# A ternary FFN in a two-layer decoder: up half out of PSUM through ScalarE, product, scaling and rounding on GpSimd

**Profile.** The page is one execution under the profiler, slowest core; times in us unless marked ns, Lnnn a source line. Parts: engine busy times, 40 slices in busy tenths (PEclk is TensorE's granted clock), DMA queues, the critical chain, the costliest instruction groups (busy, mean ns, idle before and its releaser), DMA issues. The chain is left out here.

```text
span 3053.3 us, 43198 instructions
## 1 busy us (share of the span) xinstructions
PE 2419.4 (79%) x15968; PEld 1411.3 (46%) x16030; DVE 1938.6 (63%) x4585; ACT 1444.2 (47%) x3177; POOL 732.4 (24%) x1088
## 2 busy tenths in 40 slices
PE   4897879868789677788778877868888688978767
PEld 2444435435455343444445544534555355545445
DVE  2655576586475778556866477657646575667667
ACT  2465434335433343243565566645655465756411
POOL 0010012000021002210033322334434353435322
PEclk8998889989899887888999889888979799999889
DMA  6253322102411112211212211121122211210000
GB/s 172 60 121 84 88 77 50 32 23 63 112 27 39 44 36 73 62 31 42 39 36 43 45 44 42 28 65 24 30 48 46 68 33 30 42 51 8 26 29 14
DMA packets 95375, 154.74 MB, mean 51 GB/s; under 512 B 12062, under 2 KB 79782, under 8 KB 88542
## 3 DMA queue, kind: packets, MB, share of 16 engines
q1 hardware_dynamic: 87358, 120.85, 17.6%
q0 software_dynamic: 7808, 31.13, 3.3%
HBM read 102.92 MB, written 49.02 MB: 50 GB/s over the span
## 5 line engine op out<-in xcount | busy, mean ns | idle before, releaser
L1697 ACT ACTIVATE prob<-bank 128x512 f32<-128x512 f32 (+3 forms) x768 | 346.2, 494 | 390.9 <-PE bank L839 198.4
L1275 DVE TENSOR_REDUCE row_max<-bank 128x1 f32<-128x512 f32 (+3 forms) x768 | 385.6, 550 | 199.8 <-PE bank L822 175.1
L1736 ACT ACTIVATE prob<-prob 128x512 f32<-128x512 f32 (+3 forms) x768 | 367.2, 523 | 136.2 <-DVE prob L1326 134.6
L819 PE MATMUL bank<-SK,SQ 102*128 102x512 bf16 (+3 forms) x768 | 246.1, 358 | 96.9 <-DMA SK<-const_ones_rows 40.3
L907 PE MATMUL bank<-SQ,SK 96*128 96x512 bf16 (+3 forms) x768 | 216.3, 353 | 110.5 <-DVE arena L1583 52.4
L1942 POOL TENSOR_TENSOR prob<-prob,Y 128x128 f32<-128x128 f32 x512 | 231.5, 475 | 266.3 <-ACT prob L1736 264.3
L839 PE MATMUL bank<-SQ,SK 105*128 105x512 bf16 (+3 forms) x768 | 249.5, 357 | 51.3 <-DVE row_max L1275 18.6
L1025 PE MATMUL bank<-arena 128*128 128x385 f32 (+2 forms) x640 | 256.7, 529 | 30.8 <-DMA arena<-VO_dram 18.1
L1326 DVE TENSOR_SCALAR prob<-bank 128x512 int32<-128x512 int32 (+3 forms) x384 | 202.4, 550 | 118.1 <-PE bank L907 116.1
L1053 PE MATMUL bank<-arena 128*128 128x256 f32 (+1 forms) x960 | 259.6, 398 | 3.4 <-DVE arena L1420 1.4
L1631 ACT ACTIVATE arena<-bank 128x256 f32<-128x256 f32 (+5 forms) x260 | 131.9, 510 | 201.8 <-PE bank L756 72.9
(11 more groups left out here) (203 smaller groups left out, 4603.8 us busy)
## 6 DMA issues: line engine op xcount, KB each, us to landing
qk_dram<-qk_parts SPq DMA_DIRECT2D x128, 192.0 KB, 2.8
SQ<-qk_dram SPq DMA_DIRECT2D x32, 384.0 KB
SK<-qk_dram SPq DMA_DIRECT2D x32, 384.0 KB
SQ<-qk_dram SPq DMA_DIRECT2D x32, 256.0 KB
SK<-qk_dram SPq DMA_DIRECT2D x32, 256.0 KB
A_dram<-arena SPq DMA_DIRECT2D x48, 154.0 KB
VO_dram<-arena SPq DMA_DIRECT2D x48, 154.0 KB
arena<-fp_gu_dram POOLq DMA_DIRECT2D x4, 1408.0 KB, 7.1
```

Of the source, the lines that this page charges most:

```text
L819: mm = e.matmul(bank[:, 0:width], SQ[s][0:MAX_ROW, h, t * P:(t + 1) * P], SK[s][0:MAX_ROW, h, k0:k0 + width], start=True, stop=True)
L1275: e.reduce_max(row_max[:, h, t, half:half + 1], bank[:, 0:max_width(t, half)], AX.X).then_inc(vector_emptied, 1)
L1697: e.activation(prob[number % NPROB][:, 0:width], bank[:, 0:width], ACT.Exp).then_inc(scalar_emptied, 1)
L1736: e.activation(pr, pr, ACT.Square, bias=EPS_POW / 2, scale=0.5).then_inc(squared, 1)
```

**Starting point.**

- time, median of 3 (lowest to highest): 3061.58 us (3059.11 to 3064.3)
- profiled execution: time, span: 3054.64 us, 3053.3 us
- granted TensorE clock, mean: 0.896 of full speed
- PE busy: 2419.4 us (79%)
- VectorE (DVE) busy: 1938.6 us (63%)
- ScalarE (ACT) busy: 1444.2 us (47%)
- GpSimd (POOL) busy: 732.4 us (24%)
- the up half's product on VectorE, L1496: 64 instructions, 644.6 to 1877.5 us

**Computes.**

```
def _act_quant(x):
    scale = 127.0 / jnp.clip(jnp.max(jnp.abs(x), axis=-1, keepdims=True), 1e-05)
    xq = jnp.clip(jnp.round(x * scale), -128.0, 127.0) / scale
    return x + jax.lax.stop_gradient(xq - x)

def _bitlinear(x, w):
    return jnp.einsum('bsi,oi->bso', _act_quant(x), _weight_quant(w))
gate = jax.nn.silu(_bitlinear(x, w_gate))      # 256 -> 1024
up = _bitlinear(x, w_up)                       # 256 -> 1024
return _bitlinear(gate * up, w_down)           # 1024 -> 256
```

**Patch.** ScalarE copies each half of the up product from PSUM to a new SBUF buffer `b_uv`, with the token's scale; GpSimd multiplies it into `b_hid`. VectorE keeps the maximum and the reciprocal of the quantisation; GpSimd does the two passes over 1024 columns that scale, round and clip. In the order of steps `b_quant` of a tile now comes after `b_hT` of the tile before it instead of ahead of it. Three semaphores are added.

```diff
--- before.py
+++ after.py
@@ -321,14 +321,14 @@
         elif stage in (2, 3):
             yield ("b_gate", b, t, stage - 2), 560
             yield ("b_up", b, t, stage - 2), 560
-            if stage == 3:
-                yield ("b_quant", b, t), 0
         elif stage == 4:
             yield ("b_hT", b, t), 750
+        elif stage == 5:
+            yield ("b_quant", b, t), 0
         else:
             yield ("b_down", b, t), 1100
     yield ("b_begin", b), START_COST
-    yield from staged(NT, ((0, 0), (2, 2), (3, 2), (4, 3), (1, 1), (5, 3)), pieces)
+    yield from staged(NT, ((0, 0), (2, 2), (3, 2), (4, 3), (5, 2), (1, 1), (6, 3)), pieces)
 
 
 def ffn1_steps(b):
@@ -398,7 +398,7 @@
     "x_out", "b_T", "b_gate", "b_up", "b_hT", "b_down", "f_T", "f_gate", "f_up", "f_hT", "f_down"))
 EMPTIED_BY_ACT = frozenset((
     "xnT", "gate", "values", "exp", "yT", "diag_decay", "ctxT", "fold_kv", "fold_A", "fold_V", "fp4w_T", "x_T", "x_pT",
-    "b_T", "b_hT", "f_T", "f_hT"))
+    "b_T", "b_up", "b_hT", "f_T", "f_hT"))
 RING = 6
 NPROB = 12
 
@@ -557,8 +557,8 @@
                                    ([2, XHEADS[l]], F32)))
         TERN = FF0 * C // P
         tern_raw, tern_tmp, tern_bf, tern_s = carve(([3, TERN], F32), ([TERN], F32), ([TERN], BF16), ([8], F32))
-        b_xqf, b_xq, b_xT, b_sig, b_hid, b_gu, b_dn, b_hq, b_hT, b_sc = carve(
-            ([C], F32), ([2, C], BF16), ([2, CC, P], BF16), ([FF0], F32), ([2, FF0], F32), ([2, CC, FF0], BF16),
+        b_xqf, b_xq, b_xT, b_sig, b_uv, b_hid, b_gu, b_dn, b_hq, b_hT, b_sc = carve(
+            ([C], F32), ([2, C], BF16), ([2, CC, P], BF16), ([FF0], F32), ([FF0], F32), ([2, FF0], F32), ([2, CC, FF0], BF16),
             ([FF0 // P, C], BF16), ([2, FF0], BF16), ([FF0 // P, P], BF16), ([4, 8], F32))
         w4_raw, w4_q, w4_t1, w4_t2, w4_amax, w4_T = carve(
             ([2, FF1], F32), ([2, FF1], F32), ([2, FF1], F32), ([FF1], F32), ([2, 2, FF1 // BLK], F32), ([2, HALF], F32))
@@ -603,6 +603,7 @@
         tern_made, tern_stored = sem("tern_made"), sem("tern_stored")
         b_xq_made, b_scales_made, b_tanh_made, b_hq_made = (
             sem("b_xq_made"), sem("b_scales_made"), sem("b_tanh_made"), sem("b_hq_made"))
+        b_hid_made, b_hid_scales, b_hid_rounded = sem("b_hid_made"), sem("b_hid_scales"), sem("b_hid_rounded")
         w4_here, w4_stored = [sem(f"w4_here{i}") for i in range(2)], [sem(f"w4_stored{i}") for i in range(2)]
         w4_inverted, w4_scaled, w4_rounded, w4_made = (
             sem("w4_inverted"), sem("w4_scaled"), sem("w4_rounded"), sem("w4_made"))
@@ -1487,22 +1488,16 @@
                 e.scalar_tensor_tensor(b_hid[:, t % 2, cols], b_sig[:, cols], 1.0, bank[:, :], ALU.add,
                                        ALU.mult).then_inc(vector_emptied, 1)
 
-            def b_up(b, t, half):
-                bank = bank_of("b_up", b, t, half)
-                cols = slice(half * HALF, (half + 1) * HALF)
-                go.wait_ge(*full("b_up", b, t, half))
-                go.wait_ge(*empty("b_gate", b, t, half))
-                go.wait_ge(b_scales_made, nth["b_norm", b, t] + 1)
-                e.scalar_tensor_tensor(b_hid[:, t % 2, cols], bank[:, :], b_sc[:, t % 4, 3:4], b_hid[:, t % 2, cols],
-                                       ALU.mult, ALU.mult).then_inc(vector_emptied, 1)
-
             def b_quant(b, t):
                 si = b_sc[:, t % 4]
-                go.wait_ge(*empty("b_up", b, t, 0))
-                go.wait_ge(*empty("b_up", b, t, 1))
-                if t >= 2:
-                    go.wait_ge(*full("b_hT", b, t - 2))
-                quantised(b_hid[:, t % 2], b_hid[:, t % 2], b_hq[:, t % 2], si).then_inc(b_hq_made, 1)
+                go.wait_ge(b_hid_made, 2 * (nth["b_quant", b, t] + 1))
+                note(e.tensor_reduce(si[:, 0:1], b_hid[:, t % 2], op=ALU.max, axis=AX.X, apply_absolute_value=True))
+                after()
+                note(e.tensor_scalar(si[:, 0:1], si[:, 0:1], 1e-5, None, ALU.max))
+                after()
+                note(e.reciprocal(si[:, 1:2], si[:, 0:1]))
+                after()
+                e.tensor_scalar(si[:, 1:2], si[:, 1:2], 127.0, None, ALU.mult).then_inc(b_hid_scales, 1)
                 note(e.tensor_scalar(si[:, 5:6], si[:, 0:1], tern_scale[:, 2:3], 1.0 / 127.0, ALU.mult, ALU.mult))
 
             def b_down(b, t):
@@ -1617,7 +1612,7 @@
                   "proj": proj, "power": power, "near": near_, "far": far_, "tern_sum": tern_sum,
                   "tern_scale": tern_scale_, "tern_cut": tern_cut, "x_begin": x_begin, "x_norm": x_norm,
                   "x_score": x_score, "x_scale": x_scale, "x_out": x_out, "b_begin": b_begin, "b_norm": b_norm,
-                  "b_gate": b_gate, "b_up": b_up, "b_quant": b_quant, "b_down": b_down, "fp4w_load": fp4w_load,
+                  "b_gate": b_gate, "b_quant": b_quant, "b_down": b_down, "fp4w_load": fp4w_load,
                   "fp4w_scale": fp4w_scale, "fp4w_round": fp4w_round, "f_begin": f_begin, "f_norm": f_norm,
                   "f_round": f_round, "f_gate": f_gate, "f_up": f_up, "f_hscale": f_hscale, "f_hround": f_hround,
                   "f_down": f_down})
@@ -1846,6 +1841,15 @@
                 e.activation(b_sig[:, half * HALF:(half + 1) * HALF], bank[:, :], ACT.Tanh,
                              scale=b_sc[:, t % 4, 2:3]).then_inc(b_tanh_made, 1)
 
+            def b_up(b, t, half):
+                bank = bank_of("b_up", b, t, half)
+                cols = slice(half * HALF, (half + 1) * HALF)
+                number = nth["b_up", b, t, half]
+                go.wait_ge(*full("b_up", b, t, half))
+                if number >= 2:
+                    go.wait_ge(b_hid_made, number - 1)
+                e.activation(b_uv[:, cols], bank[:, :], ACT.Copy, scale=b_sc[:, t % 4, 3:4]).then_inc(scalar_emptied, 1)
+
             def b_hT_(b, t):
                 bank = bank_of("b_hT", b, t)
                 go.wait_ge(*full("b_hT", b, t))
@@ -1887,7 +1891,7 @@
             walk({"xnT": xnT_, "qk": qk, "cut": cut, "gate": gate, "values": values, "decays": decays_, "exp": exp,
                   "out": out_, "yT": yT_, "diag_decay": diag_decay, "power": power, "square": square,
                   "out_both": out_both, "ctxT": ctxT, "fold_kv": fold_kv, "fold_A": fold_A, "fold_V": fold_V,
-                  "fp4w_T": fp4w_T, "x_T": x_T, "x_exp": x_exp, "x_pT": x_pT, "b_T": b_T, "b_gate": b_gate,
+                  "fp4w_T": fp4w_T, "x_T": x_T, "x_exp": x_exp, "x_pT": x_pT, "b_T": b_T, "b_gate": b_gate, "b_up": b_up,
                   "b_hT": b_hT_, "f_T": f_T, "f_gate": f_gate, "f_hT": f_hT_})
 
 
@@ -1982,6 +1986,22 @@
                 load(b_gu, tern_dram[0:2].rearrange("a p (c n) -> p a c n", c=CC))
                 load(b_dn, tern_dram[2].rearrange("p (k n) -> p k n", n=C))
 
+            def b_up(b, t, half):
+                cols = slice(half * HALF, (half + 1) * HALF)
+                go.wait_ge(*empty("b_gate", b, t, half))
+                go.wait_ge(*empty("b_up", b, t, half))
+                e.tensor_tensor(b_hid[:, t % 2, cols], b_hid[:, t % 2, cols], b_uv[:, cols],
+                                ALU.mult).then_inc(b_hid_made, 1)
+
+            def b_quant(b, t):
+                number, hid = nth["b_quant", b, t], b_hid[:, t % 2]
+                go.wait_ge(b_hid_scales, number + 1)
+                e.tensor_scalar(hid, hid, b_sc[:, t % 4, 1:2], ROUND, ALU.mult, ALU.add).then_inc(b_hid_rounded, 1)
+                go.wait_ge(b_hid_rounded, number + 1)
+                if t >= 2:
+                    go.wait_ge(*full("b_hT", b, t - 2))
+                e.tensor_scalar(b_hq[:, t % 2], hid, ROUND, 127.0, ALU.subtract, ALU.min).then_inc(b_hq_made, 1)
+
             def fp4_scaled(dst, src, n, amax, which):
                 nb = n // BLK
                 return e.tensor_tensor(dst.rearrange("p (k d) -> p k d", d=BLK), src.rearrange("p (k d) -> p k d", d=BLK),
@@ -2032,8 +2052,8 @@
 
             begin()
             walk({"cut": cut, "v_decayed": v_decayed_, "square": square, "fold_begin": fold_begin, "x_begin": x_begin,
-                  "x_norm": x_norm, "x_scale": x_scale, "b_begin": b_begin, "fp4w_scale": fp4w_scale,
-                  "fp4w_round": fp4w_round, "f_begin": f_begin, "f_norm": f_norm, "f_round": f_round,
+                  "x_norm": x_norm, "x_scale": x_scale, "b_begin": b_begin, "b_up": b_up, "b_quant": b_quant,
+                  "fp4w_scale": fp4w_scale, "fp4w_round": fp4w_round, "f_begin": f_begin, "f_norm": f_norm, "f_round": f_round,
                   "f_hscale": f_hscale, "f_hround": f_hround})
```

**Forecast.** VectorE was taken to set the pace where the change acts, with TensorE getting its banks back at VectorE's rate; savings of 11, 11, 6 and 7 us, 35 us off 3061.6, gave 3027 us, range 3003 to 3056.

**Effect.** The kernel now needs 0.96% more time.

The changed kernel took 3090.18 us (median of 4, 3086.62 to 3094.29), the kernel before 3061.31 us beside it. The ratio is 1.0096, 95% interval 1.0082 to 1.0109: slower by 29 us. The profiled execution's span is 3087.5 us against 3053.3, and the mean granted clock 0.886 against 0.896.

The account below looks back on a forecast made before the run.

Parts of the forecast that it names:

- VectorE is nearly full where the FFN runs, and 94 us of its work goes away: FFN's first stretch: VectorE busy 38.3 and 34.4 of 40 us; the change takes 2.94 us a tile, 94 us over 32 tiles.
- GpSimd takes two products and two passes in 4.5 to 6 us a tile: GpSimd, each FFN tile of about 10 us: two products of about 1.0 us, two passes of 1.2 to 2 us.
- It fits into an idle engine, so it is priced at nothing: GpSimd in the FFN: the moved 4.5 to 6 us a tile fits, with some crowding beside layer 1.
- TensorE's work is taken as fixed (60.7 us of the first 80): First 80 us: TensorE has 60.7 us of work; with small gaps the stretch will not fall much below 69 us.
- The 94 us, where VectorE is full, bring 35 us: Four FFN stretches: 11 us saved in each of the first two, then 6 and 7 us; 35 us off in sum.
- The rival: VectorE's maximum waits for ScalarE's copy and GpSimd's product, 3 to 3.5 us a tile: near 3070 us; chance of slower 0.06.

**Why the prediction was wrong.**

The prediction was 3027 us (3003 to 3056), 86% for faster; measured were 3090.2 us, against 3061.3 us before the change. The main cause of the 29 us is one instruction of each tile: the second rounding pass on GpSimd takes 3.63 us, and with other operations in it (1.05 us; called the quick pass below) the kernel takes 3060.9 us. The steps of the prediction:

**VectorE is nearly full where the FFN runs, and 94 us of its work goes away: nearly right as an amount.** The 94 us are a sum of durations, and neighbouring instructions overlap a little in the trace (before, in the FFN's first stretch, one starts at 667.40 us and takes 0.29 us, the next starts at 667.62 us). VectorE's busy time over the span fell by 69 us (1938.6 to 1869.8), and by 80 us (to 1858.2) with only the operations of the last pass altered. In the four FFN passes it was then 234.4 us of 372; before the change it was 314.9 us of 368.

**GpSimd takes two products and two passes in 4.5 to 6 us a tile: mis-sized, and the main cause of the slowdown.** The products (1.27 us) and the first pass (1.13 us) came out near the estimate of 1.0 and 1.2 to 2 us. The second pass, subtract and minimum over 1024 columns, took 3.63 us, which makes 7.3 us a tile in all. It was priced from a cast and a product of two tensors, as if an instruction's cost on GpSimd depended on its columns alone. With multiply and add in its place, same operands and types, the pass took 1.05 us and the kernel 3060.9 us: the slowdown falls from 0.96% to 0.08%, with zero inside its interval. The same exchange in the old order of steps moved 3090.4 to 3062.1 us. The 29 us are its price where the product has moved too. With the product back on VectorE and the slow pass left on GpSimd the kernel took 3075.8 us, 14 us less than the changed kernel. So the costs of the pieces do not add up one by one, and what the slow pass costs without the moved product is not known. ScalarE's two copies took 1.4 us a tile, against about 1.2 us forecast.

The Trainium skill, "GPSIMD Engine Reference", section 4.1, says that one-input elementwise work runs there at roughly line rate. The trace agrees for the pass with multiply and add, 1.05 to 1.13 us for 1024 columns, and differs for the pass with subtract and minimum, 3.63 us; the measurement decides.

**It fits into an idle engine, so it is priced at nothing: the wrong measure.** GpSimd was idle, but TensorE's transposes of a tile cannot start until the tile's passes are done. Between a tile's rounding and its transposes lie the next tile's products, except for the last tile of each of the four FFN passes, which has no next tile. There the step went from 3.0 to 3.8 us to 8.4 to 9.0 us, 21.1 us of the 34.0 us by which the four passes grew in the profiled executions. TensorE stood for 4.31 us in one of them, and the attention, in the same order, stood with it. Not all of this is the slow pass: with the quick pass the last tiles' steps are still 5.0 to 6.1 us, 21.0 us in all against 13.6 us before. So 13.7 us of the 21.1 us go with the slow pass, and 7.4 us stay. The bodies of the four passes lose 16.3 us with the quick pass, and are then 3.4 us shorter than before the change.

What the slow pass did in the bodies shows in one place of the first FFN pass: it held up two short VectorE instructions (0.41 to 1.05 us and 0.29 to 1.14 us) right ahead of the gate product that TensorE waited for. How the 16.3 us divide between such holds and others was not measured apart.

**TensorE's work is taken as fixed (60.7 us of the first 80): it was not.** Over the four FFN passes, with nearly the same number of products, TensorE was busy 278.2 us before, 301.7 us in the changed kernel and 287.3 us with the quick pass; its waits there sum to 94.3, 106.6 and 89.6 us. So in the changed kernel TensorE's busy time grew by 23 us and its waits by 12 us, and with the quick pass the waits are shorter than before while the products take 9 us more. The granted clocks of the four passes were 0.94, 0.91, 0.94 and 0.93 before; the windows over the four passes of the changed kernel (stretch, us, busy us and instructions of TensorE, its weight loads, VectorE, ScalarE and GpSimd, granted clock, DMA share, GB/s):

```profile
651.00:749.00 98.00, 74.56 (x488) 41.78 (x486) 62.48 (x159) 49.74 (x93) 58.55 (x33) 0.87 0.10 19
1044.00:1149.00 105.00, 74.69 (x438) 39.13 (x439) 70.27 (x171) 47.66 (x82) 58.36 (x32) 0.79 0.01 2
1482.00:1574.00 92.00, 72.06 (x456) 40.76 (x457) 47.37 (x134) 50.88 (x97) 60.18 (x36) 0.89 0.11 20
1822.00:1930.00 108.00, 80.37 (x691) 45.50 (x689) 65.10 (x164) 69.20 (x144) 78.99 (x78) 0.85 0.17 32
```

One case: behind a wait of 3.76 us for the gate product, the first product of 512 columns took 0.39 us and a later one 0.63 us; the granted clock is 1.00 from 671.3 to 675.6 us and 0.57 from 675.6 to 679.6 us. TensorE had stood still from 671.3 to 675.1 us, and then the clock went from the higher of its two levels, 2.4 GHz, to the lower, 1.2 GHz. No run holds the clock fixed, so what the waits would cost without it is not known.

**The 94 us, where VectorE is full, bring 35 us: the second step that failed.** With the slow pass out of the way the gain did not appear: 3060.9 us in the new order and 3062.1 us in the old, against 3058.9 and 3058.5 us of the kernel before beside them. The windows over the four FFN passes (columns as above), of the kernel before:

```profile
644.00:735.00 91.00, 70.53 (x482) 39.05 (x488) 80.39 (x191) 40.91 (x78) 0.17 (x1) 0.94 0.11 20
1029.00:1126.00 97.00, 67.01 (x433) 36.53 (x441) 85.64 (x203) 37.62 (x67) 0.00 (x0) 0.91 0.01 2
1458.00:1543.00 85.00, 67.69 (x447) 39.12 (x456) 67.62 (x164) 42.40 (x82) 1.17 (x3) 0.94 0.11 21
1791.00:1886.00 95.00, 72.92 (x684) 42.30 (x692) 81.23 (x194) 61.38 (x129) 22.08 (x46) 0.93 0.20 36
```

and of the kernel with the quick pass:

```profile
649.00:742.00 93.00, 74.18 (x482) 41.34 (x486) 60.06 (x158) 48.54 (x92) 37.27 (x33) 0.87 0.10 20
1036.00:1134.00 98.00, 71.46 (x433) 37.73 (x441) 67.07 (x172) 47.53 (x82) 37.68 (x32) 0.84 0.01 2
1465.00:1550.00 85.00, 67.22 (x451) 39.40 (x458) 47.03 (x132) 50.64 (x98) 39.23 (x36) 0.94 0.11 21
1798.00:1894.00 96.00, 74.42 (x686) 43.72 (x693) 60.24 (x163) 69.53 (x144) 58.68 (x78) 0.89 0.19 36
```

VectorE is busy 63% of them (86% before) and they are no shorter, 372 us against 368. In the first 80 us VectorE fell from 72.7 to 55.2 us, near the 52 us forecast, but the first FFN pass went from 90.9 to 93.4 us, where 11 us less were forecast. What VectorE no longer works it waits. In the first of the four FFN passes alone it waited 9.8 us for GpSimd's product (nothing before), 7.7 us for ScalarE's tanh (3.3 before) and 5.9 us for TensorE's row-maximum scores (none listed before); who waited for whom, us, times, longest:

```profile
DVE arena L1494 <- POOL arena L1993: 9.8, 5, 3.1
DVE arena L1488 <- ACT arena L1841: 7.7, 9, 2.6
DVE row_max L1276 <- PE bank L823: 5.9, 5, 2.4
```

And TensorE still waited for the gate product, which stayed on VectorE, behind the next tile's norm: three rows of that pass sum to 12.2 us with the quick pass, and to 9.5 us in the kernel before (there the gate product is L1487). The quick pass, then the kernel before:

```profile
PE bank L1073 <- DVE arena L1488: 5.8, 2, 3.0
...
PE bank L840 <- DVE arena L1488: 3.6, 2, 3.4
PE bank L820 <- DVE arena L1488: 2.8, 1, 2.8
```

```profile
PE bank L1072 <- DVE arena L1487: 5.2, 2, 2.7
...
PE bank L839 <- DVE arena L1487: 2.2, 2, 2.0
PE bank L819 <- DVE arena L1487: 2.1, 1, 2.1
```

So a VectorE that is 96% busy in a 40 us stretch did not mean that each microsecond taken off it is one off the stretch. The reading that fits these rows is that the pace is set by chains that go from engine to engine in one order: products, tanh, gate product, bank free. The offload left this chain as it was and made another longer (copy, product, maximum, two passes, transposes). How much of the lost gain is this chain, how much the longer last tiles (7.4 us) and how much the lower clock (9 us of TensorE's time), which overlap, no run separates.

The comparison depends on the order of steps. The kernel before with the new order alone took 3071.4 us, and the whole offload with the quick pass, in that order, 3060.9 us: there it is worth 10 us. In the old order it is worth nothing (3062.1 against 3058.5 us). Moving the two passes alone, with the quick operations, was not run.

**The rival, VectorE's maximum waiting in order for GpSimd's product at 3 to 3.5 us a tile, gives all 94 us back and ends near 3070 us: it was on the right side, but not by its reason.** Its price was also set against the whole 94 us, of which the forecast itself let only 35 us come back. The wait exists, at half the price (46.7 us over the span, 1.5 us a tile), and stayed at 41.2 us in the kernel that took 3060.9 us. By itself it does not explain the 29 us. It may be part of why the offload gained nothing: with the product back on VectorE, and so without this wait, the kernel with the slow pass took 3075.8 us, 14 us less than the changed one.

**The new order of steps was not priced.** On the kernel before it costs 12.5 us by itself (3071.4 us), while in the changed kernel it makes no difference (3090.2 us with the new and 3090.4 us with the old order). Why it costs in one and not in the other stays open.

**What to carry to other kernels.**

Before moving an instruction to another engine, look for a row of that engine with the same kind of instruction and the same operations: two instructions with the same shapes and types differed by 3.5 times on GpSimd here. Then lay the moved instructions end to end at the last tile of a pipeline, where nothing hides them: even with the quick pass the four last tiles took 7.4 us more, twice what the bodies of the passes gained (3.4 us). And a high busy share is not yet a bound: in a kernel that walks one list on all engines, ask which engine-to-engine chain is shortened, not only which engine is relieved, and look whether the engine that waits will also run slower behind its waits.

**What the runs showed of the hardware that was not expected.**

GpSimd's instruction with subtract and minimum took 3.62 to 3.77 us each of the 32 times in the changed kernel, and 1.04 to 1.08 us with multiply and add in its place. Whether it is the minimum, the subtraction or the pair was not tried. Another kind of instruction on GpSimd, which subtracts one tensor from another over 512 columns, took 1.16 us in the kernel before, no more than the 1.27 us of the product of two tensors over as many columns; that is a hint, not a proof, that subtraction alone is not what is slow.

Beside it, VectorE's short instructions over 256 columns were held up in two parts of the 3.63 us, its first 1.2 us and its last 1 us. L1459 and L1461 are the two passes with which VectorE rounds a later tile's norm. Of L1459 (0.35 us when free), three that started 0.07 to 0.08 us into the slow pass took 1.11 us, all fifteen that started between 1.1 and 2.6 us into it took 0.35 us, and one at 3.13 us took 0.64 us. Of L1461 (0.29 us when free), those that started at 1.22 and 1.51 us took 0.29 to 0.30 us and those that started at 2.63 us took 1.13 to 1.14 us, to just behind the end of the slow pass (so did two that started at 2.84 and 2.91 us, which took 1.00 us). The Trainium skill, "SBUF — State Buffer", section "Who interferes with whom", tells of an exclusive lock on the port pair that VectorE and GpSimd share, held for the whole instruction. The trace agrees for GpSimd's first pass, 1.11 to 1.12 us long, where a VectorE instruction that started 0.53 us into it took 0.73 instead of 0.41 us, to just behind its end; for the slow pass it shows a stretch in the middle in which VectorE ran free.
